# Another order of the steps where a state-space scan meets a mixture-of-experts layer, and within the layer's pairs

### What does this kernel compute?

```python
def block(x):                                   # x: 8 x 1024 x 128
    x = x + layernorm(ssd(layernorm(x)))        # in_proj, conv of 4 taps, scan, gate, norm, out_proj
    x = x + layernorm(ffn(layernorm(x)))
    return x

def ffn(x):
    scores = sigmoid(x @ gate_W) * route_scale
    topk_scores, topk_idx = top_k(scores, 2)
    topk_w = topk_scores / topk_scores.sum(-1, keepdims=True)
    gate_full = einsum('bsk,bske->bse', topk_w, one_hot(topk_idx, 8))
    h = gelu(einsum('bsd,edh->bseh', x, W1) + b1)
    y = einsum('bseh,ehd->bsed', h, W2) + b2
    expert_out = einsum('bse,bsed->bsd', gate_full, y)
    shared = gelu(x @ Ws1 + bs1) @ Ws2 + bs2
    return expert_out + shared
```

### Which lines change?

`LAST` and `PAIR` get another order. No instruction's operands, buffers or shapes change. Five steps move from what `PAIR` yields into the joint list (`reduce` and `weigh` of pair 2, `output` of group 0, the first routed `first` of group 2, the last `second` of group 1); `gates_out` of pair 1 and `compare` of pair 3 move the other way. In `PAIR`, `shares` of a pair's first group moves from the end of the pair ahead into the pair itself, and `reduce` and `weigh` of the next pair stand ahead of the first `gated`.

```diff
--- before.py
+++ after.py
@@ -245,44 +245,46 @@
         ]
 
         LAST = [
-            ('square', 1),
-            ('chunk', 0), ('route', 0), ('exp', 4), ('compare', 0, 0, 0), ('state', 0),
-            ('chunk', 1), ('exp', 5), ('exp', 6), ('keep', 0, 0, 0), ('outproj', 1),
-            ('chunk', 2), ('sum', 1), ('reduce', 0, 0, 0), ('exp', 7), ('ms', 1), ('chain', 1), ('weigh', 0, 0, 0),
-            ('newton', 1), ('first', 0, 0, 0), ('state', 1), ('turn', 0, 0, 0), ('gates_out', 0, 0, 0),
-            ('gates', 0, 0, 0),
-            ('chunk', 3), ('state', 2), ('apply', 1), ('shares', 0, 0, 0), ('first', 0, 0, 1), ('back', 0),
-            ('state', 3), ('gate', 0),
-            ('chunk', 4), ('gated', 0, 0, 0), ('compare', 1, 0, 0), ('x1', 1), ('logits', 0), ('first', 0, 0, 2),
-            ('keep', 1, 0, 0), ('square', 0), ('sum', 0), ('first', 0, 0, 3), ('gated', 0, 0, 1), ('gated', 0, 0, 2),
-            ('chunk', 5), ('state', 4), ('first', 0, 0, 4), ('outproj', 0), ('gated', 0, 0, 3), ('ms', 0),
-            ('chain', 0),
-            ('chunk', 6), ('state', 5), ('second', 0, 0, 0), ('second', 0, 0, 1), ('newton', 0),
-            ('chunk', 7), ('apply', 0), ('state', 6), ('second', 0, 0, 2), ('gates', 0, 1, 0), ('first', 0, 1, 0),
-            ('second', 0, 0, 3), ('shares', 0, 1, 0), ('back', 1), ('stats', 0, 0, 0), ('x1', 0), ('state', 7),
-            ('first', 0, 1, 1), ('gate', 1), ('first', 0, 1, 2), ('tail', 0), ('tail', 1), ('tail', 2), ('logits', 1),
-            ('tail', 3), ('gated', 0, 1, 0), ('gated', 0, 1, 1), ('first', 0, 1, 3), ('newton', 0, 0, 0), ('tail', 4),
-            ('reduce', 1, 0, 0), ('gated', 0, 1, 2), ('tail', 5), ('weigh', 1, 0, 0), ('tail', 6), ('first', 0, 1, 4),
-            ('tail', 7), ('gated', 0, 1, 3), ('apply', 0, 0, 0), ('turn', 1, 0, 0), ('second', 0, 1, 0),
-            ('gates_out', 1, 0, 0), ('tail', 8), ('second', 0, 1, 1), ('tail', 9), ('second', 0, 1, 2),
-            ('compare', 2, 0, 0), ('tail', 10), ('tail', 11), ('tail', 12), ('first', 1, 0, 0), ('tail', 13),
-            ('compare', 3, 0, 0), ('keep', 2, 0, 0), ('route', 1),
+            ('chunk', 0), ('route', 0), ('compare', 0, 0, 0), ('keep', 0, 0, 0), ('exp', 4),
+            ('chunk', 1), ('reduce', 0, 0, 0), ('square', 1), ('outproj', 1), ('exp', 5), ('exp', 6), ('state', 0),
+            ('sum', 1),
+            ('chunk', 2), ('exp', 7), ('ms', 1), ('chain', 1), ('first', 0, 0, 0), ('state', 1), ('newton', 1),
+            ('weigh', 0, 0, 0), ('turn', 0, 0, 0), ('apply', 1),
+            ('chunk', 3), ('gates_out', 0, 0, 0), ('gates', 0, 0, 0), ('state', 2), ('first', 0, 0, 1), ('state', 3),
+            ('back', 0), ('x1', 1),
+            ('chunk', 4), ('compare', 1, 0, 0), ('gate', 0), ('first', 0, 0, 2), ('square', 0), ('logits', 0),
+            ('gated', 0, 0, 0), ('gated', 0, 0, 1), ('first', 0, 0, 3), ('state', 4), ('keep', 1, 0, 0),
+            ('shares', 0, 0, 0),
+            ('chunk', 5), ('first', 0, 0, 4), ('sum', 0), ('outproj', 0), ('ms', 0), ('gated', 0, 0, 2),
+            ('gated', 0, 0, 3), ('chain', 0), ('gates', 0, 1, 0),
+            ('chunk', 6), ('newton', 0), ('second', 0, 0, 0), ('shares', 0, 1, 0), ('state', 5), ('second', 0, 0, 1),
+            ('chunk', 7), ('second', 0, 0, 2), ('first', 0, 1, 0), ('state', 6), ('second', 0, 0, 3), ('apply', 0),
+            ('stats', 0, 0, 0), ('x1', 0), ('first', 0, 1, 1), ('back', 1), ('state', 7), ('gate', 1),
+            ('first', 0, 1, 2), ('logits', 1), ('tail', 0), ('tail', 1), ('gated', 0, 1, 0), ('reduce', 1, 0, 0),
+            ('tail', 2), ('tail', 3), ('first', 0, 1, 3), ('gated', 0, 1, 1), ('newton', 0, 0, 0), ('tail', 4),
+            ('first', 0, 1, 4), ('gated', 0, 1, 2), ('weigh', 1, 0, 0), ('tail', 5), ('turn', 1, 0, 0), ('tail', 6),
+            ('tail', 7), ('first', 1, 0, 0), ('tail', 8), ('tail', 9), ('gated', 0, 1, 3), ('apply', 0, 0, 0),
+            ('second', 0, 1, 0), ('second', 0, 1, 1), ('tail', 10), ('second', 0, 1, 2), ('tail', 11), ('tail', 12),
+            ('compare', 2, 0, 0), ('tail', 13), ('keep', 2, 0, 0), ('reduce', 2, 0, 0), ('weigh', 2, 0, 0),
+            ('route', 1), ('output', 0, 0, 0), ('first', 1, 0, 1), ('second', 0, 1, 3),
         ]
 
         PAIR = [
-            ('stats', -1, 0), ('newton', -1, 0),
-            ('first', 0, 0, 0),
-            ('first', 0, 0, 1), ('second', -1, 1, 0), ('reduce', 1), ('store', -2, 1),
-            ('first', 0, 0, 2), ('second', -1, 1, 1), ('second', -1, 1, 2), ('apply', -1, 0), ('gates', 0, 1),
-            ('first', 0, 0, 3), ('output', -1, 0), ('weigh', 1), ('gated', 0, 0, 0),
-            ('first', 0, 0, 4), ('gated', 0, 0, 1), ('gated', 0, 0, 2), ('second', -1, 1, 3), ('gated', 0, 0, 3),
-            ('turn', 1), ('stats', -1, 1),
-            ('first', 0, 1, 0), ('store', -1, 0),
-            ('first', 0, 1, 1), ('gates_out', 1), ('second', 0, 0, 0), ('gated', 0, 1, 0), ('shares', 0, 1),
-            ('first', 0, 1, 2), ('gated', 0, 1, 1), ('gates', 1, 0), ('compare', 2), ('newton', -1, 1), ('keep', 2),
-            ('first', 0, 1, 3), ('second', 0, 0, 1), ('gated', 0, 1, 2),
-            ('first', 0, 1, 4), ('apply', -1, 1), ('shares', 1, 0), ('output', -1, 1), ('second', 0, 0, 2),
-            ('second', 0, 0, 3), ('gated', 0, 1, 3),
+            ('stats', -1, 0), ('reduce', 1),
+            ('first', 0, 0, 0), ('second', -1, 1, 0), ('newton', -1, 0), ('weigh', 1),
+            ('first', 0, 0, 1), ('store', -2, 1),
+            ('first', 0, 0, 2), ('second', -1, 1, 1),
+            ('first', 0, 0, 3), ('second', -1, 1, 2), ('gates', 0, 1), ('shares', 0, 0), ('apply', -1, 0),
+            ('gated', 0, 0, 0), ('shares', 0, 1),
+            ('first', 0, 0, 4), ('turn', 1), ('gated', 0, 0, 1), ('gated', 0, 0, 2), ('output', -1, 0),
+            ('gated', 0, 0, 3),
+            ('first', 0, 1, 0), ('store', -1, 0), ('second', -1, 1, 3),
+            ('first', 0, 1, 1), ('stats', -1, 1), ('gates_out', 1), ('second', 0, 0, 0),
+            ('first', 0, 1, 2),
+            ('first', 0, 1, 3), ('second', 0, 0, 1), ('gated', 0, 1, 0),
+            ('first', 0, 1, 4), ('gated', 0, 1, 1), ('newton', -1, 1), ('second', 0, 0, 2), ('compare', 2),
+            ('second', 0, 0, 3), ('keep', 2), ('gates', 1, 0), ('apply', -1, 1), ('gated', 0, 1, 2),
+            ('output', -1, 1), ('gated', 0, 1, 3),
         ]
 
         JOBS = [k for what, k in STEPS if what == "job"]
```

### Where does the old version spend its time?

How to read it: one execution, slowest core, us unless ns; L and a number is a source line. 1 busy time by engine, 2 the same in 40 slices (tenths; PEclk the granted TensorE clock), 3 DMA queues, 4 the chain that set the end, 5 groups by cost and what they waited for, 6 DMA issues and landing times.

```text
span 625.4 us, 10820 instructions
## 1 busy us (share of the span) xinstructions
PE 521.3 (83%) x3390; PEld 354.5 (57%) x3390; DVE 445.1 (71%) x1295; ACT 385.9 (62%) x611; POOL 348.6 (56%) x811
## 2 busy tenths in 40 slices
PE   0877368888898898898898898878986899999991
PEld 0566124655665665665565565555755577777671
DVE  5682517877977977977977977976873777777651
ACT  0874545866966966966966967963233566555651
POOL 5852014556665765765756756746767155555444
PEclk9997669999999999999999999997996899999997
DMA  9400000000000000000000000002304457665531
GB/s 252 109 2 7 15 4 3 0 20 4 18 18 3 18 19 4 18 18 3 19 20 3 17 19 3 19 18 64 94 17 102 111 137 171 155 167 152 139 82 49
DMA packets 35955, 32.69 MB, mean 52 GB/s; under 512 B 7115, under 2 KB 25340, under 8 KB 35899
## 3 DMA queue, kind: packets, MB, share of 16 engines
q1 hardware_dynamic: 34651, 31.53, 20.1%
q10 hardware_dynamic: 1248, 0.48, 0.3%
HBM read 23.05 MB, written 4.65 MB: 44 GB/s over the span
## 4 chain that ended last, share of the span: by engine, by line
PE 37%; DVE 22%; POOL 17%; issue 12%; ACT 10%; DMA 2%; SPq 1%; POOLq 0%; ACTq 0%; DVEq 0%
DVE xbc L954 9%; PE proj L1259 8%; PE proj L1205 7%; PE ys_bank L1284 4%; PE sx_bank L1284 4%; PE ys_bank L1187 3%; DVE st L855 3%; POOL xn_tile L767 3%; POOL LE L741 3%; DVE LE L942 2%; ACT LE L556 2%; DVE Xdt L935 2%; ACT L556 1%; POOL Sd L713 1%; POOL pn_b L790 1%
## 5 line engine op out<-in xcount | busy, mean ns | idle before, releaser
L954 DVE SCALAR_TENSOR_TENSOR xbc<-proj,cw,xbc 128x1021 f32<-128x1021 f32 (+2 forms) x90 | 115.1, 1279 | 12.8 <-ACT xbc L567 11.5
L748 POOL TENSOR_TENSOR Xw<-Xdt,dec_all 128x256 f32<-128x256 f32 x56 | 34.4, 614 | 129.4 <-DVE Xdt L935 129.4
L1205 PE MATMUL proj<-xT_all,w_in 128*128 128x512 f32 x180 | 92.8, 640 | 15.9 <-DVE xbc L954 15.2
L556 ACT ACTIVATE LE<-exp_bank 128x1024 f32<-128x1024 f32 x64 | 65.5, 1024 | 22.2 <-PE exp_bank L1158 22.0
L1259 PE MATMUL proj<-xT_all,w 128*128 128x512 f32 x128 | 68.1, 634 | 4.3 <-ACT exp_bank L630 4.3
L741 POOL TENSOR_TENSOR LE<-LE,xbc 128x512 f32<-128x512 f32 x56 | 71.3, 1273 | 0.0
L630 ACT ACTIVATE exp_bank<-proj,b 128x512 f32<-128x512 f32 x64 | 41.8, 664 | 41.5 <-PE proj L1259 37.1
L567 ACT ACTIVATE xbc<-proj,cb,cw 128x1024 f32<-128x1024 f32 x30 | 36.2, 1205 | 38.4 <-PE proj L1205 38.4
L1205 PEld LDWEIGHTS proj<-xT_all,w_in 128*128 128x128 f32 x180 | 32.8, 199 | 45.9 <-issue 24.8
L1187 PE MATMUL ys_bank<-LE,Xdt 128*64 128x128 f32 x512 | 52.2, 288 | 1.0 <-POOL LE L741 0.7
L962 DVE TENSOR_TENSOR St<-ys_bank,Sd 128x256 f32<-128x256 f32 x48 | 20.2, 422 | 42.2 <-PE ys_bank L1187 35.1
(11 more groups left out here) (186 smaller groups left out, 1294.5 us busy)
## 6 DMA issues: line engine op xcount, KB each, us to landing
zs<-gates SPq DMA_DIRECT2D x16, 512.0 KB, 6.1
LE<-gates SPq DMA_DIRECT2D x16, 512.0 KB, 6.8
x_all<-in_u SPq DMA_DIRECT2D x16, 256.0 KB, 5.7
x_all<-on SPq DMA_DIRECT2D x16, 256.0 KB, 2.3
out_dram<-LE SPq DMA_DIRECT2D x16, 256.0 KB, 2.4
csl<-cs_rows SPq DMA_DIRECT2D x48, 4.0 KB
w<-in_W SPq DMA_DIRECT2D x2, 256.0 KB
w_in<-in_in_proj_w ACTq DMA_DIRECT2D x1, 386.0 KB, 4.4
```

The costliest lines, as they stand in the source:

```text
L556: nc.scalar.activation(LE[:, k % TPS, :, :], exp_bank[:, :, :], ACT.Exp).then_inc(S["exp_done"], 1)
L954: nc.vector.scalar_tensor_tensor(y, seq_cols[pair_of(s, JOBS.index(c))][:, 0:SEQ - late], cw[:, c, i:i + 1], y, ALU.mult, ALU.add).then_in ...
L1205: last = mm(seq_pair[pair_of(s, k)][:, m, :], w_in[:, col:col + P], xT_all[:, at:at + MW], start=True, stop=True)
```

### How long did it take before?

| what | value |
|---|---|
| median of 3 runs | 629.76 us (629.75 to 635.1) |
| profiled execution, its own time | 627.34 us |
| span of the profile | 625.4 us |
| mean granted TensorE clock | 0.946 |
| TensorE matmul busy | 521.3 us (83%) |
| VectorE busy | 445.1 us (71%) |
| ScalarE busy | 385.9 us (62%) |
| GpSimd busy | 348.6 us (56%) |

### Faster or slower?

Run time went down by 1.0%.

The changed kernel takes 624.08 us (median of 6 runs, 622.9 to 624.69) against 629.75 us before (6 runs, 628.45 to 635.1); the ratio is 0.9897 with a 95% interval of 0.9862 to 0.9932 (here and below a ratio is not the quotient of the two medians). In the 29 runs of the kernel before that go with the first experiments (629.28 to 637.83 us) the mean granted clock falls from 0.947 to 0.925, and the longest have the lowest, while the changed kernel stays at 0.940 to 0.945, so a difference of medians holds some clock, and the profile before is of a quick run.

What follows compares the result with a forecast made beforehand. TensorE, fully busy from about 490 us, sets the end; gains lie in the joint list ahead. Join 2, start 2.5 and middle gap 0.5 make 5 us less, so 624.8 us, range 618 to 632.

Steps and rivals of the forecast that it cites:

- The pair order: Pairs, from about 490 us: TensorE is always busy, so the new order can't shorten them, only leave them or open gaps.
- The way to the other side: Pairs: VectorE's block delays gelus, 1.5 us in each of seven, less 3 us won: 637 us; slower by over 1%: 0.13.
- The start of the list: Joint list, 415 to 425 us: earlier reduction, square and sum fill 2 to 3 of 4.85 us idle; 2.5 us counted.
- The gap in the norm's tail: Joint list's middle gap, 465 to 475 us: GpSimd's Newton chains with the last group's norm keep their order; 0.5 us.
- The join: Joint list to pairs: moved TensorE steps and an earlier shared piece fill about 2 us of a 2.06 us gelu wait.

Runs made afterwards that it cites:

- the first experiments: The follow-up runs compared with the kernel before at a median of 631.16 us, not those beside its 633.67 us.
- the middle alone: Kernel before with the new order only from chunk 3 to the last scan's second gate; 629.01 us beside 633.67, ratio 0.9907.
- the first half of the list alone: Kernel before with the joint list's new order only up to the last scan's second gate, old order behind it and in the pairs; 626.66 us, ratio 0.9907.
- all five steps: Kernel before with three TensorE steps of the join and the reduction and weighing of pair 2 moved; 629.66 us beside 633.67, ratio 0.9943.

### Why was the prediction right?

The forecast was 5 us less, 624.8 us; the kernel takes 624.08 us. The sum held, and so did the outline: the pairs can't be shortened, and the gain comes from the list ahead of them. The terms inside were off in place and in cause, and that they still add up to the measured gain is in part luck.

**The main cause.** The change shortens the list that mixes the last scan with the first pairs, and nothing else. The new list with the old pair order takes 624.33 us, as the whole change does. Two parts carry it: GpSimd's and VectorE's steps in the middle of the last scan, worth 2.1 us up to the first gelu behind the routing of the last tiles, and VectorE's weighing of pair 2, which moved alone took 1.67 us off behind that gelu. With the middle alone in the new order the kernel took 629.01 us, with the weighing alone moved 631.2, beside 633.67 for the kernel before on the same chip. Read from the last unchanged VectorE gating on, the two profiles differ by 5.18 us: 2.40 up to the last scan's second gate, 0.29 from there to that gelu, and 2.48 from the gelu to TensorE's last matmuls. With the first half of the list alone in the new order the kernel's end came 3.45 us earlier behind that gating, and the stretch from the gelu stayed about as before, 123.09 us against 123.41.

**The pair order: 0, right.** TensorE is busy for 15.00 of 15 us in the pairs before and after. The way to the other side, that a block of statistics, reduction and weighing ahead of the first gating would hold up the gelus, did not come: from the gelu to the last matmuls the new pair order took 120.93 us and the old one 120.76 with the same list.

**The start of the list: 2.5 us forecast, 2.4 measured up to the second gate, but not from the start alone.** The prediction took it from the earlier reduction, square and sum in the first steps. These steps alone gave 0.7 us against the one profile of before and 1.6 us against the mean of the four profiles with the old order; the runs, 630.19 us at a ratio of 0.9974 (0.9945 to 1.0003), do not set it apart from nothing. The step that failed is that an idle gap of TensorE that is filled comes out as time: with these steps alone VectorE's update of the scan's state behind the second chunk was there 4.6 us sooner, and then TensorE stood 2.54 us (2.56 after the change) before the transpose of the routing weights, which VectorE had not weighed. Before, this weighing ended ahead of the transpose. The rest comes from the middle of the list, for which the prediction has no term. There the profiles are sharp: from the last scan's fourth state update to its second gate every full-clock profile with the old middle took 23.97 to 23.99 us and every one with the new middle 22.82 or 22.83, so 1.15 us lie there. GpSimd's decay of the state no longer stands behind the sum of the norm's squares (1.27 us), and the next update comes 2.7 us sooner, of which 1.84 are lost again one chunk on. Which of the moved steps makes up the rest is not separated.

**The gap in the norm's tail: 0.5 us forecast, 0.29 measured.** GpSimd's Newton chains stand in the same order, and the stretch took 28.05 us where it took 28.34. The size was met by chance, for two larger parts cancel in it: with the middle of the list alone in the new order the stretch took 27.39 us, 0.95 less (GpSimd's sum of the squares starts 2.39 us behind the gate, not 3.41), and the new order behind the gate gives 0.66 of it back.

**The join: 2 us forecast, 2.48 measured, by another cause than named.** The prediction read a wait of 2.06 us of TensorE for a gelu, and that a second-layer and a first-layer step moved into it, with the group's shared piece moved far ahead, would fill it. They fill 1.11 us, and the wait is 0.95: the first-layer step had stood in it before, only the second-layer tile was new. The step that failed is that the filled wait comes out as time. With these three steps alone moved, the kernel took 633.46 us, a ratio of 1.0024 (0.9987 to 1.0061), and the stretch from the gelu 124.67 us, 1.26 more than before: TensorE then waited 1.02 us for VectorE's weighing of pair 2 and 1.18 us for a gelu held up behind it, and some of its matmuls ran slow. What carries the join is that this weighing now runs ahead of the routing of the last tiles, and so no longer holds up the gating behind the gelu: moved alone, it took 1.67 us off, to 121.74 us, with TensorE's wait for the gelu still 2.07 us. Both waits stand one behind the other, the three steps shorten the first and the weighing removes the second. With all five steps moved the stretch took 121.67 us, as with the weighing alone, beside slow matmuls in that execution; the whole new list takes 120.93. Whether the remaining 0.8 us are the three steps, or the comparison of pair 3 (1.67 us of VectorE ahead of the weighing in the old order, moved out of the list by the change), or that execution's clock, is open: no run moves the comparison alone.

The trace before did hide the second wait. VectorE's weighing ended 3.7 us behind the start of the gelu, and TensorE had no wait there, because its four matmuls behind the 2.06 us took 3.09 us instead of 1.98. At full clock, in the kernel with the first half alone, the same order waits 1.18 us there, and from the gelu on it takes 123.09 us, 0.32 less than before: so about 0.3 of the join's 2.48 us are the clock.

**The gelu itself** is late for reasons the change leaves: between the last logits and the gelu ScalarE loads a function table ahead of the routing's exponential and another ahead of the gelu, 1.28 us each, before and after the change. The Trainium skill, page "ScalarE: Activation LUTs", section "What ACT_TABLE_LOAD costs", gives about 1283 ns for a load and about 1380 ns for a drain with it; the load agrees with the 1.28 us here, the drain does not show: the load starts 0.01 us behind the copy of the logits (484.46 and 484.47 us after the change), and the exponential 0.02 us behind the load (485.75 and 485.77 us).

### What carries over to other kernels?

Where several engines walk one list in a fixed order, ask of every wait that a change fills which producer ends last directly behind it: here three steps that cut a wait of TensorE from 2.06 to 0.95 us brought nothing until VectorE's 3.4 us of reduction and weighing moved as well. Put short work of an engine off the critical path (a sum, a weighing) where that engine would wait anyway, ahead of the event that its consumer waits for. Compare traces from the last unchanged instruction, and a stretch of a few us against several profiles of the same order, for one profile of it may be 1 us from the mean. Better still, cut such a stretch at an event that both orders share: from one state update to the second gate, profiles of one order at full clock differed by 0.02 us here.

### What did the hardware show unexpectedly?

The same unchanged work, up to the last unchanged gating, ended between 410.12 and 413.54 us in nine profiles of kernels that are alike up to there. The spread is larger than either half of the change's gain.

TensorE's clock made equal stretches unequal. Behind a wait of 2.06 or 2.07 us for the same gelu, with TensorE's steps in the same order, the four matmuls took 3.09 us before, 3.68 us in the kernel with the middle of the list alone and 1.98 us in two others, those with the first half alone and with the weighing alone; the window from 485 to 495 us had a granted clock of 0.83 before and 1.00 after. The two granted levels are 1.2 and 2.4 GHz. In the two slow ones TensorE had also waited 0.78 and 1.09 us for a tile of the last norm, some 6 us ahead of the gelu, in the two fast ones 0.27 and 0.33 us; one profile of each kernel does not show whether that wait or the execution makes the difference.
